# Stacked fp16 terms by 0/1 matmuls, relative rows stored from ScalarE's queue into four buffers, and a new build-time order

## The chip, the cores and the metric

The kernel runs on all 8 cores of one Trainium2 chip as one program. Each core has its own four of the 32 batches, and the cores don't exchange anything. The metric is device time in microseconds: that of the slowest core, median over the runs.

## What is computed

Input `x` is (32, 128, 256) and the context `ctx` has the same shape. Four residual steps follow, the sublayers' outputs scaled with tanh of a gate:

```python
x = x + tanh(g_xattn[0]) * cross_attention(layernorm(x), ctx)     # 16 heads of 16
x = x + tanh(g_ffn[0])   * ragged_attention(layernorm(x))         # 8 heads of 32, quarters of the sequence see 256, 128, 64, 32 features
x = x + tanh(g_xattn[1]) * decayed(layernorm(x), ctx, ctx)        # q * scan(0.9 * r + k * v)
x = x + tanh(g_ffn[1])   * relative_block(layernorm(x))
```

The relative block is what the change touches:

```python
q, k, v = heads(x @ wq), heads(x @ wk), heads(x @ wv)             # x: its layer norm, 16 heads of 16
p  = heads(pe @ wp)                                               # 255 positions
ac = einsum('bihd,bjhd->bhij', q, k)
bd_full = einsum('bihd,phd->bhip', q, p)
bd = bd_full[:, :, i, i - j + S - 1]                              # each row shifted by its own index
att = softmax((ac + bd) * scale)
src = src + (att @ v) @ wo
x2  = layernorm(src)
gate = top 4 of 32 of sigmoid(x2 @ sel_w)
out = src + sum over experts e of gate[e] * relu(x2 @ keys[e]) @ values[e]
```

## The kernel before

**Steps and units.** A core works on 12 steps: cross, ragged and relative attention, each for batches 0 to 3 (`SEQUENCE`, line 52; `step(layer, b)` gives the number). A step's softmax is cut into units of four heads: four units in cross and relative, two in ragged. After relative attention of batches 0 and 1 the experts of this group begin (line 868: 16 chunks of 2 experts, `q` = 0 to 15); those of batches 2 and 3 follow as `q` = 16 to 31.

**One relative batch.** `queries_keys` (line 722) projects keys and queries into bank 3, two fp32 tiles of 128 x 256. ScalarE's `high_parts` (line 937) writes their fp16 high parts, VectorE's `low_parts` (line 1140) the fp16 low parts into `qk_parts`. A product of fp32 quality is made of four fp16 terms (high x high, high x low, low x high, low x low), and these are stacked along the contraction: a head has 16 rows, four terms make 64, so two heads fill 128 partitions. The stacked form `qk_stack` is made by DMA: SP's `store_parts` (line 566) writes the parts to the DRAM tensor `qk_scratch` with every part at its terms' places, three DMAs, and `load_stack` (line 580) reads the stack back, 128 partitions of 8 rows of 256 fp16. Then for each pair of heads `rel_products` (line 760) multiplies the queries with the positions' stack into the one bank 6, 128 x 512, and ScalarE's `rel_copy` (line 946) copies it into `rel_rows`, which has two buffers of one unit (four heads x 256). A copy into a buffer waits until the unit stored from it two units earlier is in DRAM (lines 950 to 953). SP's `store_rel` (line 587) writes a unit, 512 KB, to `rel_scratch` (batch, unit, head, row, 256), in runs of 1 KB; SP's `load_shifted` (line 592) waits for that store and reads the unit back, 256 KB in runs of 512 bytes, with a row pitch of 255 elements, which does the shift. VectorE adds the scores (line 1152), takes maxima (line 1159), ScalarE takes the exponentials (line 963), TensorE transposes (line 806), VectorE or ScalarE copies (lines 1170, 970), TensorE multiplies with the values (line 818).

**Queues.** SP issues nearly all DMA in order, and a wait in its queue holds all that stands behind: loads of weights, `store_parts`, `load_stack`, `store_rel`, `load_shifted`. ScalarE issues three small loads at the start only (line 914).

**The order.** Nothing decides at run time. `timetable()` (line 164) simulates the five in-order queues with assumed durations (`add`, line 175: engine, stage, its ns, its inputs, and for a DMA the ns for which it holds the transfer engines) and writes the order in which each engine is given its steps. Among the steps that could start within `PATIENCE` ns on the engine that is free first it takes the one with the highest urgency: the length of the way to the end, plus `HASTE` of its step or `STAGE_HASTE` of its kind, less `IDLE` for each ns of waiting (lines 320 to 336). Banks 3 and 4 are shared by projections, transposes and outputs: a user takes the bank and the next must wait for the copy out of it (`take`, line 699).

**Experts.** `hidden(q)` (line 867): 12 fp16 matmuls of 256 columns; ScalarE `hidden_high` (line 1011), VectorE `hidden_low` (line 1226); `outputs` (line 885) twice 6 matmuls; VectorE `add_outputs` (line 1230). Their fp32 weights are loaded in chunks, scaled on GpSimd (line 657), split into fp16 parts by ScalarE (line 990) and GpSimd (line 664), in four staging buffers. GpSimd also computes every 1/sqrt(var) (`invert`, line 633).

Two lines that carry the change's subject:

```python
sp.dma_start(rel_scratch[b, u].rearrange("h i r -> i h r"), relrow[:, u % 2]).then_inc(rel_stored[u], 16)        # line 590
src = bass.AP(qk_scratch[b % 2], 0, [[D, P], [32 * TERMS * D, 2 * GROUPS], [1, D]])                              # line 584
```

## Time and profile before

| | us |
|---|---|
| median of 3 timed runs | 293.39 (291.87 to 294.51) |
| the profiled execution | 293.01 |
| its span, slowest core (2) | 291.2 |
| spans of the 8 cores | 282.0 to 291.2 |
| TensorE busy, core 2 | 238.4 (82%) |
| VectorE busy | 216.7 (74%) |
| ScalarE busy | 145.0 (50%) |
| GpSimd busy | 107.8 (37%) |

The span runs from the first to the last instruction of the slowest core; the rest of the device time lies around it. A busy time counts time in which an instruction of the engine is in work. Matmuls are pipelined, so that a row's mean time of one is longer than the distance between two; the distance is read from merged pieces of the chain of waits. PEclk, or the granted clock, is 1.00 at 2.4 GHz and 0.50 at 1.2 GHz; values between are means over a stretch.

### The profile page before, as it was taken

What the parts mean: (1) busy time and instruction counts of PE and PEld (TensorE: products, weight loads), DVE (VectorE), ACT (ScalarE), POOL (GpSimd) and SP (SyncE); (2) the same over time, 40 slices, a digit from 0 to 9 for tenths busy, and PEclk for the clock granted to TensorE, in tenths of its full rate; (3) what the DMA queues carried; (4) which work ended last, traced back from release to release, by engine and by line L of the source; (5) the groups of instructions that cost most, each with busy time, mean ns of one, the idle gap of its engine ahead of it and who ended that gap; (6) DMA issues with size and microseconds to landing.
All of it is one profiled execution on the core that took longest, in us unless ns stands there. A gap on an engine that the chain in (4) does not pass through costs nothing.

```text
span 291.2 us, 5975 instructions; the slowest of 8 cores (282.0 to 291.2 us)
## 1 busy us (share of the span) xinstructions
PE 238.4 (82%) x1944; PEld 178.4 (61%) x1944; DVE 216.7 (74%) x562; ACT 145.0 (50%) x511; POOL 107.8 (37%) x155
## 2 busy tenths in 40 slices
PE   0579999998888486675887875999998997999994
PEld 0467677676766265352346443777676676888883
DVE  1376676999698998936644655877699899888896
ACT  2045798596479164636766553423766242122120
POOL 3048989998988867881032010000000110000000
PEclk9979999999999999975568597899999999999999
DMA  6999836422326555896694276403740000100001
GB/s 93 238 255 304 237 68 152 100 47 75 72 74 162 147 126 145 222 272 147 172 225 120 84 184 175 138 0 115 191 131 3 1 2 0 38 0 3 2 0 36
DMA packets 42781, 33.19 MB, mean 114 GB/s; under 512 B 2432, under 2 KB 41600, under 8 KB 42624
## 3 DMA queue, kind: packets, MB, share of 16 engines
q1 hardware_dynamic: 42320, 32.74, 43.9%
q8 instruction: 16, 0.26, 0.4%
q10 hardware_dynamic: 432, 0.08, 0.1%
q14 instruction: 13, 0.11, 0.1%
HBM read 21.28 MB, written 11.53 MB: 113 GB/s over the span
## 4 chain that ended last, share of the span: by engine, by line
PE 38%; DVE 22%; DMA 16%; issue 8%; POOL 8%; ACT 4%; SPq 2%; DVEq 0%; ACTq 0%
PE bank L880 13%; PE bank L901 11%; DMA rel_scratch<-rel_rows 7%; DMA rel_shifted<-rel_scratch 5%; PE bank L719 4%; DVE t L1241 3%; DMA ctxT<-in_ctxT 3%; DVE q_own L1228 2%; PE bank L806 2%; DVE probsT L1170 2%; ACT probs L963 2%; PE bank L788 2%; DVE rel_shifted L1152 2%; POOL vals_lo L669 2%; POOL keys_lo L669 2%
## 5 line engine op out<-in xcount | busy, mean ns | idle before, releaser
L1241 DVE SCALAR_TENSOR_TENSOR t<-bank,gate,t 128x256 f32<-128x256 f32 x124 | 52.9, 476 | 6.2 <-PE bank L901 6.1
L901 PE MATMUL bank<-vals_hi,q_own 128*128 128x256 f16 x256 | 49.6, 277 | 2.5 <-DVE q_own L1228 2.0
L1015 ACT ACTIVATE q_own<-bank 128x512 f16<-128x512 f32 x32 | 19.1, 596 | 56.6 <-PE bank L901 37.2
L639 POOL TENSOR_TENSOR var<-mean_var,eps 128x1 f32<-128x1 f32 x28 | 7.4, 263 | 104.2 <-DVE mean_var L1060 103.8
L963 ACT ACTIVATE probs<-bank,neg_max 128x128 f32<-128x128 f32 x96 | 33.8, 367 | 15.6 <-DVE neg_max L1164 12.9
L901 PE MATMUL bank<-vals_lo,q_own 128*128 128x256 f16 x128 | 35.5, 277 | 0.0
L963 ACT ACTIVATE probs<-rel_shifted,neg_max 128x128 f32<-128x128 f32 x64 | 24.8, 391 | 12.6 <-DVE neg_max L1159 12.4
L806 PE MATMUL bank<-shape_constants,probs 128*128 128x128 f32 x160 | 28.3, 305 | 3.3 <-ACT probs L963 2.9
L901 PEld LDWEIGHTS bank<-vals_hi,q_own 128*128 128x128 f16 x256 | 25.5, 100 | 8.0 <-DVE q_own L1228 2.6
L954 ACT ACTIVATE rel_rows<-bank 128x512 f32<-128x512 f32 x32 | 19.0, 593 | 19.1 <-PE bank L772 14.0
L880 PE MATMUL bank<-x2T_hi,keys_hi 128*128 128x256 f16 x128 | 24.9, 277 | 2.9 <-DVE q_own L1228 2.8
L818 PE MATMUL bank<-probsT,v 128*32 128x128 f32 x320 | 21.3, 304 | 6.0 <-DVE probsT L1170 5.6
L806 PEld LDWEIGHTS bank<-shape_constants,probs 128*128 128x128 f32 x160 | 19.3, 153 | 10.7 <-ACT probs L963 5.3
L1228 DVE SCALAR_TENSOR_TENSOR q_own<-bank,q_own 128x512 f16<-128x512 f32 x32 | 21.9, 684 | 5.2 <-ACT q_own L1015 5.2
L880 PE MATMUL bank<-x2T_hi,keys_lo 128*128 128x256 f16 x128 | 24.9, 277 | 0.0
L880 PE MATMUL bank<-x2T_lo,keys_hi 128*128 128x256 f16 x128 | 24.9, 277 | 0.0
L1152 DVE TENSOR_TENSOR rel_shifted<-bank,rel_shifted 128x512 f32<-128x512 f32 x16 | 11.0, 688 | 17.8 <-DMA rel_shifted<-rel_scratch 16.7
L1170 DVE COPY probsT<-bank 128x512 f32<-128x512 f32 x28 | 19.1, 683 | 2.2 <-PE bank L806 2.0
L772 PE MATMUL bank<-pos_stack,qk_stack 64*128 64x256 f16 x64 | 14.9, 321 | 6.4 <-ACT rel_rows L954 5.5
L963 ACT ACTIVATION_READ_ACCUMULATOR probs<-bank,neg_max 128x1 f32 x96 | 19.7, 205 | 0.0
L669 POOL TENSOR_TENSOR vals_lo<-vals_staged,vals_hi 128x512 f16<-128x512 f32 x12 | 14.1, 1176 | 15.0 <-ACT vals_hi L995 14.9
L818 PEld LDWEIGHTS bank<-probsT,v 128*32 128x32 f32 x320 | 10.4, 114 | 13.9 <-issue 12.5
(136 smaller groups left out, 513.9 us busy)
## 6 DMA issues: line engine op xcount, KB each, us to landing
rel_scratch<-rel_rows SPq DMA_DIRECT2D x16, 512.0 KB, 4.8
rel_shifted<-rel_scratch SPq DMA_DIRECT2D x16, 256.0 KB, 4.9
keys_staged<-in_keys SPq DMA_DIRECT2D x24, 128.0 KB, 3.1
vals_staged<-in_values SPq DMA_DIRECT2D x12, 256.0 KB, 4.2
qk_stack<-qk_scratch SPq DMA_DIRECT2D x4, 512.0 KB, 6.0
cross_weights<-in_cross_weights SPq DMA_DIRECT2D x2, 512.0 KB, 10.3
ragged_weights<-in_ragged_weights SPq DMA_DIRECT2D x1, 1024.0 KB, 15.7
relative_weights<-in_relative_weights SPq DMA_DIRECT2D x2, 512.0 KB, 7.8
```

What stands on the lines that cost most here:

```text
L669: nc.gpsimd.tensor_tensor(lo, scaled_w, hi, ALU.subtract).then_inc(lo_split, 1)
L806: ins = nc.tensor.transpose(banks[pT_bank(k)][:, i * S:(i + 1) * S], pr[:, k % 2, i, :], m["ident"])
L818: ins = nc.tensor.matmul(psY[32 * r:32 * r + 32, t, :], v[:, b, side, t * P + 32 * r:t * P + 32 * r + 32], prT[:, k % 2, i, :], start=(sid ...
L880: ins = nc.tensor.matmul(banks[hidden_bank(q)][:, j * width:(j + 1) * width], keys[kp][:, k, CHUNK * c + j, :], x2p[xp][:, k, group * widt ...
L901: ins = nc.tensor.matmul(banks[bank][:, t * D:(t + 1) * D], hT[q % 2][hp][:, j * width + t * P:j * width + (t + 1) * P], vals[vp][:, e, :] ...
L954: nc.scalar.activation(relrow[:, u % 2, 2 * i:2 * i + 2, :], bF.rearrange("p (h r) -> p h r", h=2), ACT.Copy).then_inc(rel_copied, 1)
L963: ins = nc.scalar.activation(pr[:, k % 2, i, :], own_scores, ACT.Exp, bias=nmax[:, k % 2, i:i + 1], accum_out=sums[:, b, h:h + 1])
L1015: nc.scalar.activation(hT[q % 2][0][:], banks[hidden_bank(q)], ACT.Relu).then_inc(h_hi, 1)
L1152: nc.vector.tensor_tensor(bd[:, u], banks[score_banks(k)[0]].rearrange("p (h s) -> p h s", h=4), bd[:, u], ALU.add).then_inc(rel_summed, 1)
L1170: nc.vector.tensor_copy(prT[:, k % 2], banks[pT_bank(k)].rearrange("p (h s) -> p h s", h=4)).then_inc(pT_copied_dve, 1)
L1228: nc.vector.scalar_tensor_tensor(hT[q % 2][1][:], banks[hidden_bank(q)], 0.0, hT[q % 2][0][:], ALU.max, ALU.subtract).then_inc(h_ready, 1)
L1241: nc.vector.scalar_tensor_tensor(acc[:, b], part, own, acc[:, b], ALU.mult, ALU.add).then_inc(y_added, 1)
```

## The change

The stack is made on chip. The term layout stays as it was, but instead of passing through DRAM each quarter of the stack (queries or keys, two of four row groups each) is one bank written by TensorE: four matmuls with a 128 x 128 matrix of zeros and ones as the stationary operand and the fp16 parts as the moving one, two accumulating for each row group (`pick_terms`), and one copy by ScalarE into `qk_stack` (`pick_copy`). The 0/1 matrices lie in the space of `ctxT`, the transposed context, which only cross attention reads; GpSimd zeroes them once (`clear_picks`) and ScalarE sets the ones from the identity in eight copies (`set_picks`). `qk_scratch`, `store_parts` and `load_stack` are gone. `high_parts` waits for the picks that read its buffer two batches ago.

The relative rows have four buffers instead of two, the two new ones in the space of cross attention's weights. The store is issued by ScalarE after its own second copy of the unit, instead of SP. `rel_scratch` is laid out as (batch, unit, row, head, 256), so a store is one run of 4 KB for each partition; the load still reads runs of 512 bytes. SP keeps `load_shifted`, the positions, the fetches and the staging of weights.

The timetable has the new steps, other assumed times for some DMAs (store 1460 to 1650 ns, load 730 to 1000, weights 1700 to 2200), other values in `HASTE` and `STAGE_HASTE`, and `PATIENCE, IDLE` of 100, 9 instead of 500, 10: the order of the steps on every engine differs.

```diff
+PICKS = 4
+RELS = 4
...
+def pick_bank(n, i):
+
+    return 4 if i % 2 and n < LATE else 3
...
-HASTE = [-5000, 0, 0, -2000, -5000, 0, 5000, 2000, 5000, 0, 0, 0]
+HASTE = [35000, -3000, 28000, -4000, -5000, 1000, 17000, 3000, 3000, 3000, 18000, 8000]
...
-STAGE_HASTE = dict.fromkeys(WEIGHTS, -60000) | dict.fromkeys(("square", "decayed", "decayed_copy"), 60000)
-PATIENCE, IDLE = 500, 10
+STAGE_HASTE = dict(added=-10000, bias=6000, choose=-10000, constants=-13000, copy_v=30000, decayed=60000, decayed_copy=30000, exp=-32000, expert_T=-1000,
+                   expert_copy=33000, expert_low=-6000, fetch=-55000, heads=1000, hid_high=-22000, hid_low=4000, high=-1000, inverses=-1000, low=-29000, out=2000,
+                   pick=2000, pick_copy=-1000, place=13000, pos_high=-51000, pos_load=-47000, pos_low=25000, pos_store=-22000, positions=-12000, rel=30000,
+                   rel_copy=6000, rel_load=14000, router_exp=10000, rstd=42000, scale=-60000, scale_queries=33000, scale_wq=-28000, select=29000, shift=13000,
+                   source=-10000, split_high=-60000, split_low=-61000, square=97000, stage=-6000, tanh=3000, unselect=-19000, v=1000, zero=-17000)
+PATIENCE, IDLE = 100, 9
...
-            add("act", "high", n, 0, 530, [("qk", n, 0), ("store", step(RELATIVE, b - 2), 0)])
+            add("act", "high", n, 0, 530, [("qk", n, 0), ("pick", step(RELATIVE, b - 2), PICKS - 1)])
             add("dve", "low", n, 0, 670, [("high", n, 0)], frees=3)
-            add("sp", "store", n, 0, 1950, [("low", n, 0), ("load", step(RELATIVE, b - 2), 0)], moves=1460, last=360)
-            add("sp", "load", n, 0, 500, [("store", n, 0), ("scores", step(RELATIVE, b - STACKS), 3)], moves=1460)
+            old = step(RELATIVE, b - STACKS)
+            for i in range(PICKS):
+                add("pe", "pick", n, i, 440, [("low", n, 0), ("select", 0, 0)], takes=pick_bank(n, i))
+                add("act", "pick_copy", n, i, 520, [("pick", n, i), ("scores", old, 3), ("rel", old, 7)], frees=pick_bank(n, i))
...
-                two, four = ((step(RELATIVE, (j - i) // 4), (j - i) % 4) for i in (2, 4))
+                four = step(RELATIVE, (j - 4) // 4), (j - 4) % 4
                 for h in (2 * u, 2 * u + 1):
                     half = (n, h - 1) if h else (step(RELATIVE, b - 1), 7)
-                    add("pe", "rel", n, h, 320, [("load", n, 0), ("pos_load", 0, 0), ("rel_copy", *half), ("exp", *unit(FIRST_STACK - 1))])
-                    add("act", "rel_copy", n, h, 480, [("rel", n, h), ("rel_store", *two)])
-                add("sp", "rel_store", n, u, 450, [("rel_copy", n, 2 * u + 1)], moves=1460)
-                add("sp", "rel_load", n, u, 450, [("rel_store", n, u), ("exp", *four)], moves=730)
+                    add("pe", "rel", n, h, 320, [("pick_copy", n, min(h, 1)), ("pos_load", 0, 0), ("rel_copy", *half), ("exp", *unit(FIRST_STACK - 1))])
+                    add("act", "rel_copy", n, h, 480, [("rel", n, h), ("rel_store", *four), ("out", step(CROSS, B - 1), 0)])
+                add("act", "rel_store", n, u, 450, [("rel_copy", n, 2 * u + 1)], moves=1650)
+                add("sp", "rel_load", n, u, 450, [("rel_store", n, u), ("exp", *four)], moves=1000)
...
-        add("sp", "stage", c, 0, 1400, free, moves=1700, last=360)
+        add("sp", "stage", c, 0, 1400, free, moves=2200, last=500)
...
-        relrow, bd = sb("rel_rows", [P, 2, 4, RELP]), sb("rel_shifted", [P, 4, 4, S])
-
-        table = relrow[:, 0]
+        rel_new, bd = sb("rel_rows", [P, 2, 4, RELP]), sb("rel_shifted", [P, 4, 4, S])
+
+        rel_old = weights[CROSS][:].rearrange("p w k d -> p (w k d)").rearrange("p (u h r) -> p u h r", u=2, h=4)
+        relrow = [rel_new[:, 0], rel_new[:, 1], rel_old[:, 0], rel_old[:, 1]]
+
+        picks = ctxT[:].rearrange("p b k s -> p (b k s)").bitcast(F16).rearrange("p (i part r c) -> p i part r c", i=2, part=2, r=GROUPS)
...
-        rel_scratch = nc.dram_tensor("rel_scratch", (B, 4, 4, S, RELP), F32, kind="Internal")
+        rel_scratch = nc.dram_tensor("rel_scratch", (B, 4, S, 4, RELP), F32, kind="Internal")
...
-                def store_parts(n):
-
-                    b = batch(n)
-                    if b >= 2:
-                        sp.wait_ge(stack_loaded[b % STACKS], 16 * (b // STACKS))
-                    sp.wait_ge(qk_split, b + 1)
-                    q, k = qk_scratch[b % 2][0], qk_scratch[b % 2][1]
-                    sp.dma_start(k.rearrange("p (i j) w -> p i (j w)", i=2),
-                                 parts[:, b % 2, 1].rearrange("p j w -> p (j w)").unsqueeze(1).to_broadcast([P, 2, 2 * KT * S])).then_inc(parts_stored[b % 2], 16)
-                    for j in range(2):
-                        sp.dma_start(q[:, j:TERMS:2], parts[:, b % 2, 0]).then_inc(parts_stored[b % 2], 16)
-
-                def load_stack(n):
-
-                    b = batch(n)
-                    if b >= STACKS:
-                        sp.wait_ge(scores_done, unit_index(step(RELATIVE, b - STACKS) + 1, 0))
-                    sp.wait_ge(parts_stored[b % 2], 48 * (b // 2 + 1))
-                    src = bass.AP(qk_scratch[b % 2], 0, [[D, P], [32 * TERMS * D, 2 * GROUPS], [1, D]])
-                    sp.dma_start(stack[:, b % STACKS].rearrange("p q u k s -> p (q u) (k s)"), src).then_inc(stack_loaded[b % STACKS], 16)
-
-                def store_rel(n, u):
-                    b = batch(n)
-                    sp.wait_ge(rel_copied, 8 * b + 2 * u + 2)
-                    sp.dma_start(rel_scratch[b, u].rearrange("h i r -> i h r"), relrow[:, u % 2]).then_inc(rel_stored[u], 16)
...
-                    src = bass.AP(rel_scratch, (b * 4 + u) * 4 * S * RELP + S - 1, [[RELP - 1, S], [S * RELP, 4], [1, S]])
+                    src = bass.AP(rel_scratch, (b * 4 + u) * 4 * S * RELP + S - 1, [[4 * RELP - 1, S], [RELP, 4], [1, S]])
...
+                def clear_picks():
+
+                    pool.wait_ge(qk_done, step(CROSS, B - 1) + 1)
+                    pool.wait_ge(v_done, step(CROSS, B - 1) + 1)
+                    nc.gpsimd.memset(picks[:], 0.0).then_inc(picks_zeroed, 1)
...
+                def pick_terms(n, i):
+
+                    b = batch(n)
+                    if b == 0 and i == 0:
+                        pe.wait_ge(picks_set, 4)
+                    pe.wait_ge(qk_split, b + 1)
+                    take(pick_bank(n, i), "stack")
+                    for j in range(2):
+                        for part in range(2):
+                            ins = nc.tensor.matmul(banks[pick_bank(n, i)][:, j * KT * S:(j + 1) * KT * S], picks[:, i // 2, part, 2 * (i % 2) + j, :], parts[:, b % 2, i // 2, part],
+                                                   start=(part == 0), stop=(part == 1))
+                    ins.then_inc(picked, 1)
...
-                    if h == 0:
-                        pe.wait_ge(stack_loaded[b % STACKS], 16 * (b // STACKS + 1))
+                    if h < 2:
+                        pe.wait_ge(stack_filled, PICKS * b + h + 1)
...
-                    pe.wait_ge(stack_loaded[b % STACKS], 16 * (b // STACKS + 1))
+                    pe.wait_ge(stack_filled, PICKS * (b + 1))
...
-                    wait(act, parts_stored[b % 2], 48 * (b // 2))
+                    wait(act, picked, PICKS * (b - 1))
...
+                def set_picks():
+
+                    act.wait_ge(picks_zeroed, 1)
+                    act.wait_ge(ident_loaded, 16)
+                    one = m["ident"].rearrange("p (r h d) -> p r h d", r=GROUPS, h=2)
+                    for i in range(2):
+                        for part in range(2):
+                            own_terms = picks[:, i, part].rearrange("p r (h d a c) -> p r h a c d", h=2, a=2, c=2)
+                            for other in range(2):
+                                ins = nc.scalar.activation(own_terms[:, :, :, other, part] if i else own_terms[:, :, :, part, other], one, ACT.Copy)
+                            ins.then_inc(picks_set, 1)
+
+                def pick_copy(n, i):
+                    b = batch(n)
+                    if b >= STACKS:
+                        act.wait_ge(scores_done, unit_index(step(RELATIVE, b - STACKS) + 1, 0))
+                        act.wait_ge(rel_done, 8 * (b - STACKS + 1))
+                    act.wait_ge(picked, PICKS * b + i + 1)
+                    nc.scalar.activation(stack[:, b % STACKS, i // 2, 2 * (i % 2):2 * (i % 2) + 2], banks[pick_bank(n, i)].rearrange("p (r k s) -> p r k s", r=2, k=KT), ACT.Copy).then_inc(stack_filled, 1)
+
                 def rel_copy(n, h):
                     b, u, i = batch(n), h // 2, h % 2
                     act.wait_ge(rel_done, 8 * b + h + 1)
 
-                    if u >= 2:
-                        act.wait_ge(rel_stored[u - 2], 16 * (b + 1))
-                    else:
-                        wait(act, rel_stored[u + 2], 16 * b)
-                    nc.scalar.activation(relrow[:, u % 2, 2 * i:2 * i + 2, :], bF.rearrange("p (h r) -> p h r", h=2), ACT.Copy).then_inc(rel_copied, 1)
+                    if b:
+                        act.wait_ge(rel_stored[u], 16 * b)
+                    elif u >= 2:
+                        act.wait_ge(o_done, step(CROSS, B - 1) + 1)
+                    nc.scalar.activation(relrow[u % RELS][:, 2 * i:2 * i + 2, :], bF.rearrange("p (h r) -> p h r", h=2), ACT.Copy).then_inc(rel_copied, 1)
+
+                def store_rel(n, u):
+                    b = batch(n)
+                    act.wait_ge(rel_copied, 8 * b + 2 * u + 2)
+                    act.dma_start(rel_scratch[b, u], relrow[u % RELS]).then_inc(rel_stored[u], 16)
```

## Rows read from the trace of the kernel before

**Rows 1.** The cores: span and mean granted clock.

```profile
...
core 2: 291.2 us, clock 0.923
...
core 6: 282.0 us, clock 0.942
...
```

**Rows 2.** Busy time by stretch, core 2, then core 6.

```profile
...
core 2: us, PE busy (x) PEld busy (x) DVE busy (x) ACT busy (x) POOL busy (x), PEclk, DMA share, GB/s
...
60.00:110.00 50.00, 38.98 (x328) 29.78 (x326) 44.37 (x114) 31.61 (x130) 42.47 (x59) 1.00 0.39 98
110.00:180.00 70.00, 50.03 (x316) 30.43 (x317) 42.78 (x124) 39.81 (x125) 22.81 (x33) 0.74 0.69 181
180.00:245.00 65.00, 62.72 (x550) 47.27 (x549) 54.13 (x129) 30.64 (x100) 1.78 (x4) 0.96 0.24 66
245.00:288.00 43.00, 40.35 (x367) 35.46 (x364) 37.25 (x91) 8.96 (x15) 0.00 (x0) 1.00 0.02 7
...
110.00:180.00 70.00, 55.41 (x376) 35.78 (x376) 49.73 (x137) 43.82 (x143) 22.61 (x33) 0.78 0.68 196
...
```

**Rows 3.** Chain of waits, 110 to 182 us: start, length, what.

```profile
...
by line: DMA rel_scratch<-rel_rows 27.4%; DMA rel_shifted<-rel_scratch 21.4%; DMA qk_scratch<-qk_parts 5.7%; issue 4.9%; PE bank L880 3.8%; SPq L576 3.1%; DVE rel_shifted L1152 2.9%; PE bank L833 2.9%; PE bank L772 2.8%; ACT rel_rows L954 2
...
123.02 0.36 SPq L585
...
123.43 8.83 DMA rel_scratch<-rel_rows
...
169.32 6.84 DMA rel_shifted<-rel_scratch
...
```

**Rows 4.** Waits, 110 to 180 us, core 2, then core 6.

```profile
...
DVE rel_shifted L1152 <- DMA rel_shifted<-rel_scratch: 15.4, 8, 3.6
...
ACT rel_rows L954 <- DMA rel_scratch<-rel_rows: 5.1, 3, 2.5
...
DVE rel_shifted L1152 <- DMA rel_shifted<-rel_scratch: 5.7, 6, 1.8
...
```

**Rows 5.** DMA issues: KB each, median us to landing.

```profile
...
rel_scratch<-rel_rows SPq DMA_DIRECT2D x16, 512.0 KB, 4.8
...
qk_stack<-qk_scratch SPq DMA_DIRECT2D x4, 512.0 KB, 6.0
...
```

**Rows 6.** Tile rel_scratch: store issues, landing of stores and loads.

```profile
...
L590 SPq DMA_DIRECT2D rel_scratch<-rel_rows x16: 359/360/617, 116.9 to 209.9; - x16
...
DMA to landing us min/median/max: 2.7/4.8/8.8
...
```

**Rows 7.** Timeline: batch 0's stack on SP, then TensorE.

```profile
...
105.59 0.60 SPq L573 DMA_DIRECT2D qk_scratch<-qk_parts  x1
...
109.18 0.37 SPq L585 DMA_DIRECT2D qk_stack<-qk_scratch  x1
...
114.77 0.39 PE L772 MATMUL bank<-pos_stack,qk_stack 64*128 64x256 f16 x2
...
```

**Rows 8.** Chain of waits: twelve matmuls at each clock.

```profile
...
182.04 2.56 PE bank L901 x12
...
274.46 1.31 PE bank L880 x12
...
```

**Rows 9.** Groups of instructions, whole run.

```profile
...
L1015 ACT ACTIVATE q_own<-bank 128x512 f16<-128x512 f32 x32 | 19.1, 596 | 56.6 <-PE bank L901 37.2
...
L963 ACT ACTIVATE probs<-bank,neg_max 128x128 f32<-128x128 f32 x96 | 33.8, 367 | 15.6 <-DVE neg_max L1164 12.9
...
L630 POOL MEMSET v<- 128x2048 f32 x1 | 1.8, 1805 | 0.0
...
```

**Rows 10.** Busy time by stretch, core 2, columns as in rows 2.

```profile
...
120.00:130.00 10.00, 6.72 (x37) 4.62 (x37) 6.30 (x17) 5.14 (x15) 8.72 (x13) 0.83 1.03 265
130.00:150.00 20.00, 15.20 (x88) 7.66 (x87) 10.09 (x22) 13.56 (x47) 1.95 (x4) 0.50 0.72 184
...
```

**Rows 11.** Timeline of SP's queue: the fifth issue.

```profile
...
3.17 4.08 SPq L541 DMA_DIRECT2D cross_weights<-in_cross_weights  x1
...
```

18 lines of the change are left out of this document (10 added, 8 removed).

## The prediction, made before the changed kernel was run

> **What bounds the kernel now.** Read four views, in this order. First the spans of the cores [rows 1]: core 2 took 291.2 us, core 6 with the same program 282.0, and the device time is that of the slowest. Next the busy times by stretch [rows 2]. From 180 us to 288 us TensorE is busy 103.1 of 108 us: that is the experts' part, and no wait can be taken out of it. In 60 to 110 it has 11.0 us idle, and in 110 to 180 it has 20.0 us idle with a mean granted clock of 0.74, so it alternated there between its two levels, 1.2 and 2.4 GHz. Those 70 us, from the last ragged updates through relative attention of batches 0 and 1, are where time can be won: the experts of those two batches can't begin before it ends.
>
> Third, the chain of waits through that stretch [rows 3]. By line, 27.4 + 21.4 + 5.7 = 54.5% of its 72 us, 39 us, are DMA in seven pieces of 3.8 to 8.8 us: relative rows written to DRAM, rows read back shifted, and one piece of the stacked terms. Fourth, the waits in the same stretch [rows 4]: on core 2 VectorE waited 15.4 us for shifted rows and ScalarE 5.1 us for a row buffer; on core 6 VectorE waited 5.7. Its waits differ by 9.7 us and the spans by 9.2. So in this program a microsecond of that wait costs nearly a microsecond of span. Even on core 6, though, the stretch isn't free: it pays for the low clock and for its own order.
>
> **The change, part by part.** The sum is made against the profiled execution: 293.01 us, of which 291.2 are span and 1.8 lie around it. The three timed runs have a median of 293.39, 0.13% above, so the sum carries over to them.
>
> *Shifted rows (ScalarE's own queue, four buffers, one 4 KB run a partition).* Before, a store waited on SP behind whatever SP had been given: the one whose piece is 8.83 us was issued at 123.43, only after the load of the stack at 123.02 [rows 3]. The stores land in a median of 4.8 us [rows 5]; of stores and loads together the fastest took 2.7 us [rows 6]. The 15.4 us go in part: no store waits behind SP's other waits, no copy waits for one of two buffers, and 4 MB of stack traffic (512 KB written and 512 KB read back for each of four batches [rows 5]) leave the transfer engines. A store in 4 KB runs instead of 1 KB runs is not in the trace; bounds are the fastest at 1 KB, 2.7 us, and today's median, 4.8 us; I take 4.0. Core 6, where the queue ran smoothly, still waited 5.7 us, so I leave 6.4 and count 9.0 us won (bounds 0 and 15.4). ScalarE's 5.1 us of buffer waits [rows 4] go entirely, but they feed the same chain: a late copy is a late store. I count nothing more for them (bounds 0 and 5.1). The load keeps its size and its 512-byte pieces: zero.
>
> *Stacked terms.* Batch 0's parts were issued to DRAM at 105.59, the stack's load at 109.18, and the first product that reads it began at 114.77 [rows 7]. On chip this is one pick, one copy, then the product. A pick is 4 matmuls of 256 columns; 12 such take 1.31 us at the high clock [rows 8], so 0.44 us. The copy has the form of the experts' copy out of PSUM, 596 ns [rows 9]. With hand-overs the first product is possible 1.5 us after the split and the last quarter after some 3.5. Up to 9.2 - 1.5 = 7.7 us could be won; but TensorE filled part of that time with other steps, so I take 2.5 (bounds 0 and 7.7).
>
> *What picks cost.* 4 batches x 16 matmuls = 64, at 1.31 / 12 = 0.109 us: 7.0 us of TensorE; at the low clock 12 of them take 2.56 us [rows 8], which makes 13.7. Batches 0 and 1 pick inside the stretch with 20 us idle; the others pick while experts fill the engine. I count 5.0 us lost (bounds 1.8, the last batch alone, and 13.7).
>
> *ScalarE.* It gets 16 copies of 0.60 us = 9.5 us, the eight copies that set the 0/1 matrices (128 x 128, at most 0.37 us each [rows 9], 2.9 us), and 16 stores: an issue took 0.36 to 0.62 us on SP [rows 6], and it must wait first for its own copy to finish, at some 0.2 us. In the 70 us it was busy 39.8 [rows 2]. Three batches' copies there add 7.2 us, twelve stores some 7, together 54. Behind a waiting store stand exponentials, high parts and pick copies, and TensorE's transposes wait for those. The cover is enough for a stretch of 58 us but not much less: it costs nothing in the sum and caps the gain at about 15 us. GpSimd gets one memset of 128 x 2048 f16; the same count in f32 took 1.8 us [rows 9], anywhere after the last cross projections, beside the weight splitting: zero, at worst 1.8 once. The waits on cross attention's last output and projections for the reused buffers are over long before: zero. The picks' banks 3 and 4 are shared with projections and transposes; each hand-over is one copy of 0.6 us; it is in the 5.0.
>
> *The clock.* Mean 0.74 between levels 0.5 and 1 means that 52% of the stretch was at the low one; of 50.0 us busy about 26 ran at half speed, and at the high one would have been half as long: up to 13 us (the same twelve matmuls, 2.56 against 1.31). From 120 to 130 us TensorE was busy 6.7 of 10 us, and in the 20 us after that the level was the low one throughout [rows 10]. With a third of the idle time gone I take 4.0 (bounds 0 and 13).
>
> *The order.* Priorities, patience and assumed transfer times are all new. In 60 to 110, TensorE has 11.0 us idle and GpSimd 42.5 of 50 busy [rows 2], so small rstd steps queue behind weights. I take 1.0 us won (bounds -3 and +5), since the trace can't show an order that hasn't run.
>
> Sum: -9.0 - 2.5 + 5.0 - 4.0 - 1.0 = -11.5, so 293.0 - 11.5 = 281.5 us. The 70 us stretch becomes some 59.
>
> One rule speaks against the new queue. The Trainium skill (DMA: Bandwidth & Descriptors, section Issuing engines are not separate DMA queues) says that transfers issued by different engines run on the same 16 DMA engines and interleave, so another issuing engine saves only issue time. The DMA share of 0.69 over the stretch [rows 2] agrees that the engines are well used, but not that they are full.
>
> **The rivals.** *The transfers themselves are the limit.* For: a mean DMA share of 0.69 [rows 2], and a median landing of 4.8 us where 2.7 was possible. Against: core 6 moved 196 GB/s in the same stretch [rows 2] and waited 10 us less. Then stores don't land sooner and only the stack's traffic is gone: the first term shrinks from 9.0 to 3.0, and 281.5 + 6.0 = 287.5 us. By the rule of the Trainium skill just named, this rival is the likelier one wherever the issuing isn't what is late.
>
> *The clock comes back.* If the denser stretch holds the high level, 13 us instead of 4 are won, up to ScalarE's cap: 281.5 - 9 gives 272.5. Against: dependent steps of ScalarE and VectorE remain between a unit's matmuls.
>
> *ScalarE is held by its own stores (slower).* One DMA issue on SP, the fifth after four others, held the engine 4.08 us [rows 11] with nothing to wait for but the queue. If each store does that on ScalarE, the eight stores of batches 0 and 1 take 32.6 us, and with 39.8 + 7.2 of compute ScalarE needs 79.6 us for a stretch of 70: 9.6 us more, and exponentials stand behind every one. That gives 303 us. It outweighs the gain from (70 - 47) / 8 = 2.9 us an issue. Against: the four before it had been issued within 2 us, while stores come microseconds apart, and none of SP's sixteen took over 0.62 us [rows 6].
>
> *The new order undoes it.* Copies of stacks or picks stand ahead of exponentials in the in-order queues, and the 11.5 us are given back between 60 and 180: 293 us.
>
> **How the numbers follow.** Forecast 0.60, transfers limit 0.14, clock comes back 0.14, ScalarE held 0.06, order undoes it 0.06. The predicted time is the likeliest case, 281.5 us. Its own terms and the cases beside it reach from 271 (the clock's case) to 290 (transfers limit with half of the picks at the low clock); outside lie ScalarE's case, the order's and tails, under 0.2. A measurement of this kernel can tell about 1%, so faster means below 290.5: the forecast's 0.59, the clock's 0.14 and 0.12 of the transfers' give 0.85; same has 0.08 (the order's case and a rest of the transfers'); slower has 0.07.
>
> **What would show it.** In the profile after: VectorE's wait for shifted rows at 4 to 8 us instead of 15.4, ScalarE's for stores gone; no DMA on the stack; 64 matmuls of the picks with 7 to 10 us; the mean clock of 110 to 170 above 0.8; ScalarE's idle time in the stretch halved; the first experts' products of the first chunk some 11 us earlier; and the experts' part longer by the picks alone, 2 to 4 us. I am wrong if DMA pieces still hold half of the chain there (transfers limit), if stores hold ScalarE over 1 us each, or if the experts' part is longer by more than that.

## The result, and the profile after

The changed kernel took 283.73 us (median of 4 runs, 283.32 to 284.83); the kernel before, on the same chip and in turn with it, 293.95 (291.87 to 296.44, 4 runs). The ratio is 0.9681, 95% interval 0.9616 to 0.9746: 3.2% faster. In some executions, whatever the kernel, the cores of one die show a lower clock and take longer by up to some per cent; the ratios leave these executions out, the medians don't. The profiled execution took 284.83 us, of which 283.0 are the span of its slowest core.

First the cores (span, mean granted clock), as in [rows 1]:

```profile
core 2: 278.9 us, clock 0.933
...
core 4: 283.0 us, clock 0.940
```

The slowest core is 8.2 us shorter and the spread between the cores is 4.1 us, where core 2 and core 6 lay 9.2 apart. Then the busy times by stretch of core 4, columns as in [rows 2]:

```profile
60.00:110.00 50.00, 42.11 (x345) 32.95 (x346) 39.75 (x100) 33.18 (x139) 42.39 (x56) 0.90 0.33 79
110.00:180.00 70.00, 58.26 (x440) 36.78 (x440) 51.04 (x140) 55.79 (x179) 24.70 (x39) 0.90 0.53 169
180.00:245.00 65.00, 63.04 (x577) 51.54 (x578) 58.10 (x156) 26.84 (x80) 6.36 (x8) 1.00 0.10 33
```

From 110 to 180 TensorE ran 440 matmuls instead of 316, at a mean clock of 0.90 instead of 0.74, and ScalarE is busy 55.8 us instead of 39.8. The waits of the same stretch and core (who waited for whom: total, times, longest), beside [rows 4]:

```profile
ACT qk_stack L976 <- PE bank L757: 4.9, 8, 1.4
...
DVE rel_shifted L1189 <- DMA rel_shifted<-rel_scratch: 2.8, 3, 1.8
...
ACT qk_stack L976 <- ACT cross_weights L986: 1.4, 3, 0.5
```

VectorE's wait for shifted rows fell from 15.4 to 2.8 us, and ScalarE's for a buffer is gone. Core 2 was the worst of before: over all eight cores VectorE's wait was 4.5 to 15.4 us there and is 0 to 3.2 now. The DMA issues (KB each, median us to landing) say the same, beside [rows 5]; over the eight cores these medians were 3.6 to 4.8 (mean 4.1) before and are 2.8 to 3.6 (mean 3.1) now:

```profile
rel_scratch<-rel_rows ACTq DMA_DIRECT2D x8, 512.0 KB, 3.6
rel_scratch<-cross_weights ACTq DMA_DIRECT2D x8, 512.0 KB, 3.3
```

In the chain of waits (start, length, what) only two DMA pieces of the rows are left between 110 and 182 us, 9.1 us or 13% of it where [rows 3] had 54.5%:

```profile
119.68 2.62 DMA rel_scratch<-rel_rows
122.32 6.47 DMA rel_shifted<-rel_scratch
```

Last, tile rel_scratch (durations in ns, first and last start), beside [rows 6]:

```profile
L991 ACTq DMA_DIRECT2D rel_scratch<-rel_rows x8: 326/327/350, 119.7 to 175.8; - x8
L991 ACTq DMA_DIRECT2D rel_scratch<-cross_weights x8: 326/326/327, 129.4 to 185.0; - x8
```

The sixteen stores lie between 119.7 and 185.0 us; before, between 116.9 and 209.9. The forecast didn't have that: the relative attention of nearly all four batches now stands ahead of the experts. Two rows of the tile x2T_lo, the experts' input, show what it did: the first line is the products that read it (first and last start), the second the step that writes it, once a batch. Before, core 2:

```profile
L880 PE MATMUL bank<-x2T_lo,keys_hi x128: 271/273/418, 174.0 to 283.1; 128*128 128x256 f16 x128
L1211 DVE TENSOR_TENSOR x2T_lo<-xnT,x2T_hi x4: 411/414/426, 160.6 to 239.9; 128x256 f16<-128x256 f32 x4
```

After, core 4:

```profile
L892 PE MATMUL bank<-x2T_lo,keys_hi x128: 271/273/273, 181.4 to 275.0; 128*128 128x256 f16 x128
L1248 DVE TENSOR_TENSOR x2T_lo<-xnT,x2T_hi x4: 415/416/426, 162.3 to 229.7; 128x256 f16<-128x256 f32 x4
```

The experts begin 7.4 us **later**, at 181.4. From there to the end it is 283.0 - 181.4 = 101.6 us, before 291.2 - 174.0 = 117.2. The input of the last batch is there at 229.7 instead of 239.9. So 15.6 us were won behind the experts' first product and 7.4 lost ahead of it, together the 8.2. The experts' 768 matmuls take 768 x 1.31 / 12 = 84 us [rows 8], so 33 us of other work and waits were mixed into that part before, and 18 now.

### The profile page after: what moved, and what is told of

The parts are those of the page before. It is cut to its first block, busy times and chain, and to the rows that moved or that the text cites. A ratio compares the mean times of both kernels' runs of the same rounds, so it can differ in the third digit from the quotient of the medians.

```text
span 283.0 us, 6195 instructions; the slowest of 8 cores (278.9 to 283.0 us)
## 1 busy us (share of the span) xinstructions
PE 241.5 (85%) x2008; PEld 185.0 (65%) x2008; DVE 214.8 (76%) x562; ACT 153.8 (54%) x535; POOL 109.6 (39%) x156
## 4 chain that ended last, share of the span: by engine, by line
PE 53%; ACT 15%; DVE 14%; issue 8%; DMA 7%; ACTq 1%; DVEq 0%; SPq 0%
PE bank L892 13%; PE bank L913 12%; PE bank L718 7%; ACT probs L1000 7%; PE bank L818 5%; PE bank L830 4%; DMA ctxT<-in_ctxT 3%; PE bank L800 3%; DMA rel_shifted<-rel_scratch 2%; PE bank L745 2%; DVE t L1278 2%; PE bank L845 2%; ACT cross_weights L986 2%; DVE xn L1105 2%; DVE neg_max L1201 2%
## 5 line engine op out<-in xcount | busy, mean ns | idle before, releaser
L1052 ACT ACTIVATE q_own<-bank 128x512 f16<-128x512 f32 x32 | 19.0, 594 | 55.8 <-PE bank L913 33.4
L913 PE MATMUL bank<-vals_hi,q_own 128*128 128x256 f16 x256 | 48.1, 273 | 1.1 <-DVE t L1278 0.8
L913 PE MATMUL bank<-vals_lo,q_own 128*128 128x256 f16 x128 | 34.9, 272 | 0.0
L1000 ACT ACTIVATION_READ_ACCUMULATOR probs<-bank,neg_max 128x1 f32 x96 | 20.5, 213 | 0.0
L800 PE MATMUL bank<-k_all,q_own 32*128 32x128 f32 (+1 forms) x192 | 17.4, 319 | 2.1 <-DVE k_all L1175 1.7
L1174 DVE SCALAR_TENSOR_TENSOR q_own<-bank,own_rows,own_bias 128x256 f32<-128x256 f32 x16 | 7.0, 480 | 15.9 <-PE bank L718 15.9
L1201 DVE TENSOR_REDUCE neg_max<-bank 128x4 f32<-128x512 f32 x24 | 16.2, 683 | 3.5 <-PE bank L800 3.0
L662 POOL TENSOR_TENSOR keys_lo<-keys_staged,keys_hi 128x512 f16<-128x512 f32 x12 | 14.0, 1163 | 10.6 <-ACT keys_hi L1032 10.6
L800 PEld LDWEIGHTS bank<-k_all,q_own 32*128 32x128 f32 (+1 forms) x192 | 13.1, 205 | 7.4 <-issue 3.5
```

Of the source, the lines that this page charges most:

```text
L800: ins = nc.tensor.matmul(score_part(k, i), q_own[rows, n % 2, p, t, :], k_all[rows, n % 2, t, :], start=True, stop=True)
L913: ins = nc.tensor.matmul(banks[bank][:, t * D:(t + 1) * D], hT[q % 2][hp][:, j * width + t * P:j * width + (t + 1) * P], vals[vp][:, e, :] ...
L1000: ins = nc.scalar.activation(pr[:, k % 2, i, :], own_scores, ACT.Exp, bias=nmax[:, k % 2, i:i + 1], accum_out=sums[:, b, h:h + 1])
L1052: nc.scalar.activation(hT[q % 2][0][:], banks[hidden_bank(q)], ACT.Relu).then_inc(h_hi, 1)
L1201: nc.vector.tensor_reduce(at, score_view(k), AX, ALU.max, negate=True).then_inc(max_ready, 1)
```

## The experiments

Twelve kernels ran in three groups (e1 to e4, e5 to e8, e9 to e12), each group on one chip with runs of the kernel before (medians 293.34, 295.03 and 293.13). Ratios are to before in the same group; times are compared within a group where that can be. "Frozen order" means that each engine's list of steps is the changed kernel's, and only what is named differs. Where the timetable's constants are exchanged (e1, e2, e9), the order is worked out anew from them and from the kernel's own steps: e1 has the changed kernel's priorities but not its order, and e2 and e9 have the old priorities but not the old order.

| kernel | us | ratio (95%) | first expert product | last batch's input | span |
|---|---|---|---|---|---|
| before | | 1 | 174.0 | 239.9 | 291.2 |
| changed | 283.73 | 0.9681 (0.9616 to 0.9746) | 181.4 | 229.7 | 283.0 |
| e1 new order alone | 297.43 | 1.0125 (1.0046 to 1.0204) | 193.3 | 242.2 | 295.6 |
| e2 old order, new steps | 302.56 | 1.0270 (1.0202 to 1.0339) | 173.4 | 247.7 | 299.0 |
| e3 stores on SP | 279.89 | 0.9477 (0.9391 to 0.9564) | 173.9 | 221.7 | 275.1 |
| e4 two buffers | 284.74 | 0.9682 (0.9610 to 0.9753) | 181.5 | 229.7 | 283.1 |
| e5 runs of 1 KB | 284.86 | 0.9661 (0.9588 to 0.9733) | 181.3 | 229.6 | 283.0 |
| e6 picks twice | 282.41 | 0.9599 (0.9534 to 0.9663) | 178.7 | 226.9 | 280.3 |
| e7 stack through DRAM | 310.48 | 1.0540 (1.0463 to 1.0618) | 205.3 | 253.6 | 307.0 |
| e8 stack and order alone | 281.55 | 0.9560 (0.9468 to 0.9652) | 178.5 | 226.3 | 279.6 |
| e9 stack alone, old order | 298.35 to 311.39 | none | | | |
| e10 replanned for SP | 286.25 | 0.9766 (0.9690 to 0.9842) | 173.6 | 226.2 | 282.7 |
| e11 SP and picks twice | 283.00 | 0.9650 (0.9569 to 0.9731) | 177.9 | 226.8 | 280.2 |
| e12 odd copies on VectorE | 287.23 | 0.9804 (0.9737 to 0.9872) | 184.4 | 232.2 | 285.5 |

The last three columns are from the profiled execution's slowest core, read from the same two rows as above. e3's profiled execution took 276.87 us and was the fastest of its four, so its row flatters it by some 3 us. In every kernel with the changed order frozen, the span less the last batch's input is 53.3 to 53.4 us. The part behind is fixed by the order, and an edit moves only when that input comes. The runs of e9 scatter too far for a ratio, so only their spread is given.

**e1: the order without the new steps.** The kernel before with the changed priorities, patience and assumed transfer times.

```
-HASTE = [-5000, 0, 0, -2000, ...]; PATIENCE, IDLE = 500, 10
+HASTE = [35000, -3000, 28000, -4000, ...]; PATIENCE, IDLE = 100, 9   # and the new STAGE_HASTE
```

> The kernel before, with only the changed kernel's priorities, patience and assumed transfer times; the stack still goes through DRAM, stores stay on SP, two buffers. If the gain is in the transfers' path and the order is worth the 1 us that I gave it: 292 to 295 us, as before. If the new order is what brings the gain: 284 to 288. If the order only fits a kernel whose relative rows come early (an order searched for other steps): slower than before, 296 to 302.

Measured: 297.43 us, 1.25% slower than before: the third case. The new priorities alone bring no gain. Its DMA row (slowest core, core 1: KB each, us to landing) is easily misread:

```profile
rel_scratch<-rel_rows SPq DMA_DIRECT2D x16, 512.0 KB, 3.6
```

With the stack's traffic still there, 1 KB runs, two buffers and SP's queue, the stores seem to land in 3.6 us instead of 4.8. But core 6 of the kernel before has 3.6 as well, and over the eight cores it is 3.6 to 4.3 here (mean 4.0) and was 3.6 to 4.8 (mean 4.1): the new priorities alone don't make the stores land sooner. The waits are there too (110 to 180 us, core 2):

```profile
DVE rel_shifted L1156 <- DMA rel_shifted<-rel_scratch: 6.2, 4, 2.5
ACT rel_rows L958 <- DMA rel_scratch<-rel_rows: 4.7, 2, 3.0
```

Over the eight cores VectorE still waits 4.5 to 8.7 us for shifted rows and ScalarE 2.8 to 5.9 for a buffer.

**e2: the new steps in the old order.** The changed kernel with all of e1's constants put back.

> The changed kernel with the priorities, patience and assumed transfer times of before. By my sum (order worth 1 us) 283 to 286 us. If the order carries much of the gain: 288 to 292. In the trace, the first experts' product would come near 165 us where the order favours it, against 177 to 181 in the changed kernel.

Measured: 302.56 us, 9.2 slower than before in the same group and above both ranges. Added up, the two single effects (+4.1 and +9.2) would be a kernel of 307; both together gave 283.7. The gain lies in the pair and in neither part. The windows of core 7 (columns as in [rows 2]) show the old order's trouble:

```profile
110.00:180.00 70.00, 50.14 (x338) 32.74 (x339) 43.35 (x132) 39.72 (x127) 26.76 (x41) 0.78 0.34 105
180.00:245.00 65.00, 61.06 (x539) 44.55 (x536) 50.31 (x116) 36.93 (x112) 1.78 (x4) 1.00 0.32 98
```

The first product is as early as before (173.4), but behind 180 us the DMA share is 0.32 and ScalarE is busy 36.9 us, where the changed kernel has 0.10 and 26.8: batches 2 and 3 are handled among the experts, and the last input comes at 247.7. In TensorE's list of steps the relative products of batch 3 stand behind seven chunks of experts; in the changed kernel's they stand ahead of the first, and before they stood behind two. An early start of the experts is not what makes this kernel fast.

**e3: the stores back on SP.** Frozen order; each store is put among SP's steps by its planned time.

```
-    act.wait_ge(rel_copied, 8 * b + 2 * u + 2)
-    act.dma_start(rel_scratch[b, u], relrow[u % RELS])...
+    sp.wait_ge(rel_copied, 8 * b + 2 * u + 2)
+    sp.dma_start(rel_scratch[b, u], relrow[u % RELS])...
```

> The changed kernel with its order kept on every engine, but the 16 row stores issued by SP, merged into its queue by their planned start. If the queue matters for the wait of shifted rows: that wait grows from 2.8 us towards 8 and the time to 286 to 288. If ScalarE is the bound and its stores (0.34 us of issue and 0.45 of waiting for its own copy, 0.8 us each) cost it time: 279 to 282, faster than the changed kernel. If both cancel: 283 to 285.

Measured: 279.89 us, the second case, and e4, which takes the changed kernel's time, 284.74 in the same group: with ScalarE's queue the kernel is 4.9 us slower (6.0 by the ratios). What a store costs ScalarE stands in the timeline of ScalarE in the changed kernel (start us, us, what, idle before):

```profile
142.54 0.59 ACT L986 ACTIVATE cross_weights<-bank 128x512 f32<-128x512 f32 x1
143.16 0.33 ACTq L991 DMA_DIRECT2D rel_scratch<-cross_weights  x1
143.61 0.60 ACT L976 ACTIVATE qk_stack<-bank 128x512 f16<-128x512 f32 x1 [0.48 <-ACT cross_weights L986]
144.10 0.59 ACT L986 ACTIVATE cross_weights<-bank 128x512 f32<-128x512 f32 x1
144.58 0.40 ACT L1000 ACTIVATE probs<-rel_shifted,neg_max 128x128 f32<-128x128 f32 x1
```

A copy of 128x512 starts, and the next instruction 0.48 us later (144.10 to 144.58); with a store between, 1.07 us later (142.54 to 143.61). So a store takes 0.59 us of ScalarE: its wait for the copy to finish and the issue. Sixteen are 9.4 us, all but one before the experts begin at 181.4. And ScalarE is what the stretch waits for there, as its chain of waits shows (start, length, what):

```profile
141.13 1.51 ACT probs L1000 x8
142.65 0.49 ACT cross_weights L986
143.16 0.33 ACTq L991
143.74 0.27 issue
144.10 0.59 ACT cross_weights L986
144.69 1.52 ACT probs L1000 x8
146.22 0.49 ACT cross_weights L986
146.73 0.33 ACTq L991
147.18 0.60 ACT qk_stack L976
```

The windows of e3's core 6:

```profile
110.00:180.00 70.00, 61.08 (x503) 38.50 (x501) 55.96 (x156) 60.87 (x201) 25.42 (x38) 0.98 0.58 184
```

In the same 70 us ScalarE ran 201 instructions instead of 179 and TensorE 503 matmuls instead of 440, and the clock was 0.98 instead of 0.90 (0.98 on seven cores, 0.93 on one). How much of the 4.9 us is ScalarE's time and how much came with the clock this run can't tell; e11 bears on it. Stores landed in 2.9 to 3.7 us on SP's queue (medians of the eight cores), on ScalarE's in 2.8 to 3.6. The Trainium skill (DMA: Bandwidth & Descriptors, section Issuing engines are not separate DMA queues) says that whoever issues a transfer, it runs on the same engines, and only issue time is saved. The landing times agree; here the issue time was not saved but moved to a busier engine. e3 is faster than the kernel before and the changed one.

**e4: two buffers.** Frozen order; `relrow[u % 2]`, with the waits on the store of two units before.

> The changed kernel with its order kept, but two row buffers: a copy waits for the store of two units before. Stores now land in 3.3 to 3.6 us and units are some 3 to 4 us apart, so that a wait of up to 1 us comes with some of the sixteen copies that open a unit. If the buffers carry part of the gain: 286 to 289 us, with ScalarE waiting over 4 us for stores. If the faster stores alone have removed that wait: 283 to 285.

Measured: 284.74, ratio 0.9682 against 0.9681: the second case. The spare buffers are worth nothing: from 110 to 180 us seven cores never waited for a store of two units back, and core 0 once, for 0.6 us.

**e5: runs of 1 KB.** Frozen order; the layout of before in DRAM.

```
-    nc.dram_tensor("rel_scratch", (B, 4, S, 4, RELP), ...)
+    nc.dram_tensor("rel_scratch", (B, 4, 4, S, RELP), ...)
```

> The changed kernel with the relative rows laid out in DRAM as before (four runs of 1 KB a partition instead of one of 4 KB, both for the store and for the shifted load's source); same order, same queue, same four buffers. Changed kernel 283.73. Theory A, the long run is what made the stores land in 3.3 to 3.6 us instead of 4.8: the median landing goes back to 4.5 to 5 us, the path batch by batch gets about 1.3 us longer where DMA stands in the chain of waits (7% of it), VectorE's wait for shifted rows grows by 3 to 6 us and the time is 285 to 288. Theory B, the stores land sooner because the stack's 4 MB are gone: landing stays under 4 us, and the time is 283 to 284.5.

Measured: 284.86, ratio 0.9661; theory B, as far as the time goes (284.5 was its upper end, e4 took 284.74). The landing did change. Core 3, which has 3.2 and 3.0 us in the changed kernel:

```profile
rel_scratch<-rel_rows ACTq DMA_DIRECT2D x8, 512.0 KB, 4.1
...
rel_scratch<-cross_weights ACTq DMA_DIRECT2D x8, 512.0 KB, 3.7
```

Over the eight cores it is 3.2 to 4.6 us (mean 3.8) where the changed kernel has 2.8 to 3.6 (mean 3.1), and the DMA share from 110 to 180 is 0.58 to 0.62 instead of 0.52 to 0.57. So with the long run a store lands some 0.6 us sooner here (on SP's queue only 0.1: e3 3.4, e8 3.5), and the time doesn't feel it. Theory B's reason (the stack's traffic) has a share too: with 1 KB runs on SP's queue the mean is 4.0 us with it (e1) and 3.5 without it (e8).

**e6: each pick twice.** Frozen order.

```
-    for j in range(2):
+    for j in (0, 1, 0, 1):
```

> The changed kernel with every group of the picks' four matmuls run twice on TensorE (the second pass overwrites the same sums), so 64 matmuls of 256 columns more, some 7 us of TensorE at the high level; nothing else changes. Theory A, as the forecast had it, TensorE's busy time is on the path for about half to two thirds: 283.73 + 3 to 5 = 287 to 289. Theory B, ScalarE and not TensorE sets the pace of the stretch of batches 0 and 1, and only the picks that run beside the experts count: +1 to +3, 285 to 287. Theory C, picks hold up the split of a batch (high part, low part, pick, copy) where everything waits, and each costs more than itself: over 291.

Measured: 282.41, in the group in which e5 took 284.86. All three theories expected a loss; 64 more matmuls cost nothing, and if anything brought 2 us (the intervals overlap). The windows of core 3:

```profile
110.00:180.00 70.00, 61.51 (x522) 41.30 (x526) 52.01 (x146) 56.81 (x186) 23.71 (x37) 1.00 0.56 175
```

The granted clock is 1.00, the level of 2.4 GHz throughout, on all eight cores; in the changed kernel it is 0.88 to 0.93. In 61.5 us of busy time TensorE ran 522 matmuls, in the changed kernel 440 in 58.3 (core 4): the 64 added ones and 18 others. In the 5 us from 170 to 175 core 4 of the changed kernel is at 0.51 and runs 24 matmuls, e6's core 4 is at 1.00 and runs 41. So the other matmuls, faster by the clock, paid for the added ones. Which pause of TensorE had let the clock fall, and that it was filled by the added work, wasn't singled out. The Trainium skill (TensorE: Matmul & The Clock Gate, section HAM oscillation — how this bites in real kernels) tells of kernels whose short bursts between waits fall back to the low clock again and again, and advises to regroup or pad the work; this row agrees, and here padding came at no charge.

**e7: the stack through DRAM in the new order.** Frozen order; picks, their copies and the 0/1 matrices left out, SP's store and load of before at the first pick's place.

> The changed kernel in the changed order on every engine, but the stacked terms go through DRAM again: SP stores the parts and loads the stack at the place of the first pick's planned time; picks, their copies and the making of the 0/1 matrices are left out of TensorE, ScalarE and GpSimd. Row stores stay with ScalarE, four buffers, 4 KB runs. Theory A, the stack on chip is what makes the new order work (the order expects a stack some 3 us after the split and DRAM gives it after 9 us): 5 to 6 us more of a stall for each of the first two batches and some for the others, less 5 us of picks: 290 to 297, with DMA back in the chain of waits at over 12%. Theory B, the gain is from the shifted rows and the order, and picks cost what they save: 281 to 285.

Measured: 310.48 us; theory A, and much more than its 290 to 297. The chain of waits, core 1:

```profile
133.28 0.61 SPq L607
133.92 4.40 DMA qk_scratch<-qk_parts
139.13 6.04 DMA rel_shifted<-rel_scratch
...
157.72 3.60 DMA qk_scratch<-qk_parts
161.87 6.63 DMA rel_shifted<-rel_scratch
```

For two batches there stands now a transfer of the parts before the transfers of the rows, and the clock of 110 to 180 falls to 0.61. TensorE's weight loads waited 13.0 us for the stack in two of these places (the waits of 60 to 245 us, same core):

```profile
ACT rel_rows L1020 <- PE bank L818: 36.1, 10, 9.5
...
PEld bank L818 <- DMA qk_stack<-qk_scratch: 13.0, 2, 7.1
```

and ScalarE 36.1 us for the products that need it. The order gives no other work for these gaps: it expects the stack 3 us after the split. That is why the new order needs the stack on chip; why the stack needs the new order is the question of e2 and e9. Against e5 in the same group the way through DRAM costs 25.6 us in this order.

**e8: the stack and the order alone.** Stores on SP, two buffers, 1 KB runs: the kernel before plus the on-chip stack and the new order.

> The kernel before with the on-chip stack and the changed order alone: row stores are issued by SP (at their planned time), two row buffers, 1 KB runs. It puts together three edits whose single effects are: stores on SP -3.8 (measured), two buffers +1.0 (measured, within its interval of nothing), 1 KB runs (in this call). Theory A, the effects add: 279.9 + 1 + 0 to 3 = 280 to 284, so that the stack and the order carry the whole gain. Theory B, they need each other: with SP's queue and two buffers a store that lands late holds the next copy again, VectorE's wait for shifted rows is back over 8 us and the time is over 286.

Measured: 281.55 us, ratio 0.9560; the effects add. The whole gain is here without a line of the stores' part. Against e1 (ratio 1.0125), which has the same priorities, queue, buffers and runs and lacks the stack on chip, that is 5.65% of 293 = 16.6 us. Part of it may be the order, as e1's was worked out for the steps of before.

**e9: the stack alone in the old order.** As e8 with e1's constants put back, the store planned on SP.

> The kernel before with the on-chip stack alone: the priorities, patience and assumed transfer times of before, row stores issued and planned on SP, two buffers, 1 KB runs. The changed kernel with the old order took 302.6 and before 293.3. Theory A, the new order alone makes the stack's steps work: in the old one picks and their copies stand in the wrong places of the in-order queues, and this kernel is as slow as the changed one in the old order, 299 to 304. Theory B, in the old order it was ScalarE's stores that cost: the stack alone brings what the forecast gave it or less, 288 to 294.

Measured: 298.35 to 311.39 in six runs, before 293.13. No ratio can be given, but the two lowest, 298.35 and 298.53, are 5.2 and 5.4 us above before: theory A. So most of what made e2 slow (9.2) was not ScalarE's stores. What in these orders it is (a single step, or all of batches 2 and 3, which stand among the experts as in e2) stays open.

This kernel also shows what the stack alone does to the shifted rows. It has SP's queue, two buffers, 1 KB runs and the old priorities, and its waits (110 to 180 us) and landings on core 6 are:

```profile
DVE rel_shifted L1185 <- DMA rel_shifted<-rel_scratch: 1.3, 2, 1.0
...
rel_scratch<-rel_rows SPq DMA_DIRECT2D x16, 512.0 KB, 3.3
```

On all eight cores VectorE waits 1.0 to 1.6 us, where it was 4.5 to 15.4 before: the wait goes with the stack's way through DRAM. Whether it was its 4 MB of traffic or its waits in SP's queue isn't separated. The landings are 3.3 to 4.1 us over the cores (mean 3.6), before 3.6 to 4.8 (mean 4.1): the stores land half a microsecond sooner without the stack's traffic, and the wait falls by far more.

**e10: replanned.** The stores on SP in the timetable too: `add("sp", "rel_store", ...)`, order worked out anew.

> The changed kernel with the row stores on SP, in the timetable as well: the changed constants stay, and the order of every engine is worked out anew with the store as a step of SP. With the order frozen this edit gave 279.9. Theory A, the priorities are robust to one small step: 278 to 283. Theory B, priorities fit only the one set of steps that they were searched with (as the new order without the stack, 297.4, and the old order with it, 302.6, suggest): a changed step shifts the whole order, 285 to 300.

Measured: 286.25, 6.4 us more than e3 with the same instructions (8.5 by the ratios, each of them good to 0.8 or 0.9%): theory B. The experts begin at 173.6, as in e3, but the last batch's input comes at 226.2 instead of 221.7, and from there it is 56.5 us to the end instead of 53.4.

**e11: e3 with each pick twice.**

> The changed kernel with the row stores issued by SP in the frozen order (279.9) and every pick group's matmuls run twice. With ScalarE's stores the second run cost nothing (282.4 against 283.7 to 284.9), while the granted clock from 110 to 180 us went from 0.90 to 1.00. Theory A, the extra matmuls cost their own time, and the higher clock paid for it; where the clock is already 0.98, as with the stores on SP, they cost some 2 to 5 us: 282 to 285. Theory B, picks lie beside ScalarE's work and cost nothing whatever the clock: 279 to 281.

Measured: 283.00, 3.1 more than e3; by the ratios (0.9650 and 0.9477) 5.1. Theory A: where the clock is high already (0.98 in e3, and 1.00 here), 64 matmuls cost 3 to 5 us of the 7.0 that they take. That is the price of the picks where the clock doesn't change with them.

This kernel and e6 differ only in who issues the stores. They took 283.00 and 282.41 us, in two groups (ratios 0.9650 and 0.9599), and the last batch's input came at 226.8 and 226.9. So with each pick run twice and the clock at 1.00 in both, the stores on ScalarE cost nothing that can be told, where e3 had gained 4.9 us. Either part of e3's gain came with its clock (0.98 for 0.90), or TensorE, with 128 picks, sets the pace in both. No run separates the two.

**e12: two of four copies on VectorE.** e3 with `nc.vector.tensor_copy` for the second and fourth quarter.

> The changed kernel with the row stores on SP in the frozen order (279.9) and, of the four copies that fill a batch's stack, the second and the fourth on VectorE instead of ScalarE, at their planned times; nothing else moves. Eight copies of 0.6 us leave ScalarE, which was busy 60.9 of the 70 us from 110 to 180, and go to VectorE, busy 56.0. Theory A, ScalarE sets the pace of that stretch: three batches' six copies less give -1 to -3 us, 277 to 279. Theory B, the stretch is now near what TensorE needs (61.1 of 70 at a clock of 0.98) and the engines are evenly loaded: 279 to 281. Theory C, a copy on VectorE waits behind sums of shifted rows, and the stack comes later: 282 or more.

Measured: 287.23, 7.3 more than e3 (9.6 by the ratios): theory C. The timeline of VectorE, core 6, around batch 0's second quarter:

```profile
113.63 1.12 DVE L1114 TENSOR_SCALAR aux_all<-x_all,mean_var,rstd 128x256 f32<-128x256 f32 x1
114.79 0.42 DVE L1104 BATCH_NORM_STATS2 bn_stats<-aux_all 128x6 f32<-128x256 f32 x1
...
115.35 0.66 DVE L1192 CAST qk_stack<-bank 128x512 f16<-128x512 f32 x1
```

The copy stands behind a normalization that VectorE had been given first, 1.7 us long (theory C had named the sums of shifted rows). The view of the tile qk_stack on this core lists who waited for its copies and products (us, times):

```profile
  ACT rel_rows L1000: 7.0, 7
  PE bank L758: 3.3, 2
```

In e3 the same two waits were 0.8 and 0.4 us. ScalarE was busy 49.0 us in 110 to 180 (core 7), not 60.9, but with 161 instructions instead of 201: the six copies are some 3.6 us of that, and the rest is work that came later. TensorE's clock was 0.88 there. That ScalarE is the fullest engine doesn't mean that any step taken from it helps.

## Why the prediction was right or wrong

The time was right: 281.5 forecast, 283.7 measured. The reasons were so in part, and the sum came out near by luck.

*The rate.* The step "in this program a microsecond of that wait costs nearly a microsecond of span" was read from cores 2 and 6 alone. The same trace has two cores that go against it, core 3 with a span of 287.9 us and core 7 with 288.5 (VectorE's wait, 110 to 180 us, before, core 3 and core 7):

```profile
DVE rel_shifted L1152 <- DMA rel_shifted<-rel_scratch: 14.6, 8, 3.5
...
DVE rel_shifted L1152 <- DMA rel_shifted<-rel_scratch: 4.5, 2, 2.7
```

Ten microseconds less of that wait, and the span is no shorter. So the wait's whole length couldn't be taken over into the sum.

*Shifted rows, -9.0.* The wait fell by 12.6 us, more than the 9.0, to 2.8, less than the 4 to 8 that were to be left. What that was worth in time isn't shown. Of the causes given, moving the store to ScalarE's queue costs 4.9 us and brings nothing (e3), the buffers bring 0 (e4) and the long runs 0 (e5), though with these a store lands 0.6 us sooner (forecast 4.0 us, measured 3.1). The third cause is the one that the runs bear out: the stack's way through DRAM. With it and the new priorities VectorE still waits 4.5 to 8.7 us (e1), without it and with the old ones 1.0 to 1.6 (e9). So the wait belongs to the stack's part of the change and not to the stores' part.

*Stacked terms, -2.5, up to 7.7.* Too small. With the new priorities the stack on chip is worth 16.6 us (e8 against e1), in the frozen order 25.6 (e7 against e5). The step that failed is "TensorE filled part of that time with other steps, so I take 2.5", and the bound of 7.7 with it. With the old priorities the same stack brings no gain at all (e9, e2). A price read from the trace of one order isn't the price in another.

*Picks, +5.0.* 64 more of them cost 3 to 5 us beside stores on SP (e11) and nothing in the changed kernel itself (e6), so the size is right only where the clock stays as it is. The place is wrong: "the others pick while experts fill the engine" doesn't hold, as all 64 lie before the experts:

```profile
L757 PE MATMUL bank<-qk_parts,ctxT x64: 269/272/421, 115.4 to 176.0; 128*128 128x256 f16 x64
```

*ScalarE, zero in the sum.* Here the forecast failed. Its busy time was right (54 and 55.8), a store's price nearly so (7 us for twelve; 0.59 x 12 = 7.1), and the conclusion wrong: "the cover is enough". It was right about where the cover ends, but counted on a stretch that waits for DMA; once DMA leaves the chain, ScalarE holds much of it. The stores' place costs 4.9 us (e3 against e4), of which a part may have come with the clock (e6 and e11). The rival "ScalarE is held by its own stores" had the mechanism and a price seven times too high (4.08 us each; its row is the sixth issue on SP's queue, not the fifth).

*The clock, -4.0.* The mean rose from 0.74 to 0.90, as asked for (above 0.8). Its single price can't be read off; e6 shows that a rest was left.

*The order, -1.0.* The largest miss. The new priorities are worth 302.6 - 284.7 = 18 us with the new steps (e2 against e4) and -4 us with the old ones (e1). Behind it is the first step of all: "it is the experts' part, and no wait can be taken out of it". TensorE was busy there, but 33 us weren't experts' matmuls; 15.6 us went, where 2 to 4 us were to be added. The check "the first products some 11 us earlier" came out as 7.4 later.

*The rivals.* "The transfers are the limit" fell: DMA pieces are 13% of the chain of waits and not half of it, and a landing that is 0.6 us longer costs no time (e5). "The clock comes back" fell in its price: at 0.98 the kernel took 279.9 us (e3) and at 1.00 with the picks doubled 282.4 (e6), not 272.5. "The order undoes it" fell for the change as a whole; e1, e2, e9 and e10 show that an order that doesn't fit costs 4 to 9 us, but not that it does so by copies ahead of exponentials, as that rival had it.

The sum came out near because two gains that were too small (stack, order) stood against a stretch that was to be 11 us shorter and a cost that was left out. That the number was right proves none of the steps.

## What to carry to other kernels

When a change brings new steps together with a new order, price the pair: each part alone may lose (here +4 and +9 us) and the pair win 10. Then ask for each part that was carried along whether it pays (here the stores on ScalarE cost 5 us). Before a wait is priced by comparing two cores, look at all of them. A DMA issued by a busy compute engine cost it here its wait for its own copy as well as the issue (0.59 us, not 0.33), so try it on an idle queue. For a kernel that ends with a long dense part, look at when the last input of that part arrives, not at when the part begins: from there to the end was 53.4 us in nine kernels of one order.

## What the runs showed of the hardware

- With 64 matmuls more in the stretch the granted clock was 1.00 on all eight cores instead of 0.88 to 0.93, and the run wasn't longer (e6); with the clock already at 0.98 they cost 3 to 5 us (e11).
- A DMA issue on ScalarE behind its own copy took 0.59 us: 0.33 of issue, the rest a wait for that copy.
- A 512 KB store from ScalarE's queue landed in 3.8 us with runs of 1 KB (e5) and in 3.1 with runs of 4 KB (changed kernel); from SP's queue with runs of 1 KB it was 4.0 us beside the stack's traffic (e1) and 3.5 without it (e8). From SP's queue with runs of 4 KB it was 3.4 (e3), so the run's length counted for 0.6 us on one queue and 0.1 on the other. Each is the mean of eight cores' medians, and cores of one execution lie up to a microsecond and more apart.
- The same copy from PSUM, 128x512 f32 to f16, took 0.60 us on ScalarE and 0.68 on VectorE (medians, e12).
